# Three additions per unit moved from VectorE to accumulating DMAs

## The diff under test

Each half's h is stored to DRAM once (1 MB). The addition of h to a unit becomes an accumulating DMA on GpSimd's queue that reads h from DRAM and adds it into the unit's slice of the result in SBUF (256 KB, in runs of 64 values). The additions of x and of beta become one accumulating DMA each for a whole half (1 MB each); beta is first written to DRAM as 128 equal rows. The load of x per unit is gone. Later operations of the epilogue move to later steps, and the loops run 24 steps past the last unit in place of 20.

```diff
     xT_d = io["xT"].rearrange("(k p) n -> p k n", p=P)
     adjT_d = io["adjT"].rearrange("b (c t p) (q i) -> b q c p t i", p=P, t=JQ, q=2)
     rows_d = io["rows"]
+    h_t = io["heads"].rearrange("(r t p) d -> p r t d", p=P, t=IT)
 
     with ExitStack() as ctx:
         def sb(name, shape, dt=F32):
...
         att = sb("att", [P, 2, IT, D])
         sq = sb("sq", [P, IT, E])
         scrap_h = sb("scrap_h", [P, 4 * D], BF16)
-        xr = sb("xr", [P, 2, IT, E])
         s_head = sb("s_head", [P, 2, IT])
         m_head = sb("m_head", [P, IT])
         r_head = sb("r_head", [P, IT])
...
                 src = rows_d[r, h * IT:(h + 1) * IT, :].rearrange("t i -> (t i)").partition_broadcast(P)
                 sp.dma_start(sbc[:, slot, :], src).then_inc(sbc_in[slot], 16)
 
-            def load_residual(k):
-                h, slot = k % H, k % 2
-                if k >= 2:
-                    sp.wait_ge(z_made, k - 1)
-                sp.dma_start(xr[:, slot, :, :], x_t[:, k // H, :, h * E:(h + 1) * E]).then_inc(xr_in[slot], 16)
+            def store_h(r):
+                sp.wait_ge(hs_copied, r * IT + IT)
+                b, q = r // 2, r % 2
+                sp.dma_start(h_t[:, r, :, :], hs[:, b % 2, q * IT:(q + 1) * IT, 0:D]).then_inc(h_stored[q], 16)
 
             def store_out(r):
                 sp.wait_ge(fin_made, r + 1)
...
                 sp.dma_start(dst, src.partition_broadcast(P)).then_inc(gamma_in, 16)
             load_x(8)
             load_x(9)
+            sp.wait_ge(gamma_in, 48)
+            sp.dma_start(io["beta_rows"], beta_bc[:]).then_inc(beta_in, 16)
             store_rows(0)
             load_s(0)
             load_s(1)
             store_rows(1)
+            store_h(0)
+            store_h(1)
             for n in range(NQ + TAIL):
                 k, c = n // 4, n % 4
                 b, m = n // QB, n % QB
...
                     load_x((b + 1) * 8 + m // 2 + 1)
                 if b + 2 < B and m in (14, 16):
                     load_x((b + 2) * 8 + m // 2 - 7)
-                if c == 2 and 0 <= k - 1 < U:
-                    load_residual(k - 1)
                 if b + 1 < B and m in (20, 28):
                     store_rows((b + 1) * 2 + (m == 28))
-                if n % 16 == 0 and n >= 32:
-                    store_out((n - 32) // 16)
+                if b + 1 < B and m in (15, 23):
+                    store_h((b + 1) * 2 + (m == 23))
+                if n % 16 == 6 and n >= 38:
+                    store_out((n - 38) // 16)
             sp.wait_ge(out_stored[0], B * 16)
             sp.wait_ge(out_stored[1], B * 16)
 
...
                     pool.wait_ge(xor_made, 16 * (r - 2) + 12 + c + 1)
                     pool.wait_ge(m_checked, 4 * (r - 2) + c + 1)
                 pool.dma_start(m8[:, r % 2, c * JQ:(c + 1) * JQ, :], adjT_d[r // 2, r % 2, c]).then_inc(m_in[r % 2][c], 16)
+
+            def add_h(k):
+                r, h = k // H, k % H
+                pool.wait_ge(att_made, k + 1)
+                pool.wait_ge(h_stored[r % 2], (r // 2 + 1) * 16)
+                pool.dma_start(att_of(k), h_t[:, r, :, h * E:(h + 1) * E], accum_op=ALU.add)\
+                    .then_inc(h_added[k % 2], 16)
+
+            def add_x(r):
+                pool.wait_ge(norm_step, 4 * r + 4)
+                pool.dma_start(att[:, r % 2, :, :], x_t[:, r, :, :], accum_op=ALU.add).then_inc(x_added[r % 2], 16)
+
+            def add_beta(r):
+                pool.wait_ge(x_added[r % 2], (r // 2 + 1) * 16)
+                if r == 0:
+                    pool.wait_ge(beta_in, 16)
+                src = io["beta_rows"].unsqueeze(1).to_broadcast([P, IT, D])
+                pool.dma_start(att[:, r % 2, :, :], src, accum_op=ALU.add).then_inc(beta_added[r % 2], 16)
 
             def head_mean(k):
                 pool.wait_ge(s1_made, k + 1)
...
             pool.wait_ge(consts_set, 3)
             for n in range(NQ + TAIL):
                 k, c = n // 4, n % 4
-                if c == 0 and k + 4 < U:
+                if c == 2 and k + 4 < U:
                     load_mask(k // H + 1, k % H)
-                if c == 1 and 0 <= k - 2 < U:
+                if c == 0 and 0 <= k - 2 < U:
+                    add_h(k - 2)
+                if c == 3 and 0 <= k - 2 < U:
                     head_mean(k - 2)
-                if c == 1 and 0 <= k - 3 < U:
+                if c == 2 and 0 <= k - 3 < U:
                     head_scale(k - 3)
                 if n % 16 == 12 and n >= 28:
-                    row_scale((n - 28) // 16)
+                    add_x((n - 28) // 16)
+                if n % 16 == 15 and n >= 31:
+                    add_beta((n - 31) // 16)
+                if n % 16 == 2 and n >= 34:
+                    row_scale((n - 34) // 16)
             pool.wait_ge(met_done, 1)
             pool.partition_all_reduce(broken_all[:], broken[:, 6:7], P, RMAX).then_inc(viol_step, 1)
             pool.wait_ge(viol_step, 1)
...
                 act.wait_ge(hp_made, t + 1)
                 if b >= 2:
                     act.wait_ge(hb_made, (b - 1) * 8)
-                    act.wait_ge(o_made, (b - 2) * UB + (H if m < IT else UB))
+                    act.wait_ge(h_stored[m // IT], (b - 1) * 16)
                     act.wait_ge(lc_made, (b - 1) * 2)
                 act.activation(hs[:, b % 2, m, :], hp[:, t % 2, 0:HL], ACT.Copy).then_inc(hs_copied, 1)
 
...
                 b, m = n // QB, n % QB
                 if n < NQ:
                     signs(n)
-                if c == 0 and 0 <= k - 3 < U:
+                if c == 2 and 0 <= k - 3 < U:
                     squares(k - 3)
                 high = builds_ago(n, 2, 3)
                 if high:
...
                 dve.scalar_tensor_tensor(out=att_of(k), in0=u_sb[:, :, 0:E], scalar=0.0, in1=over_e(rden[:, k, :]),
                                          op0=ALU.max, op1=ALU.mult).then_inc(att_made, 1)
 
-            def add_h(k):
-                b, q, h = unit(k)
-                dve.wait_ge(att_made, k + 1)
-                src = hs[:, b % 2, q * IT:(q + 1) * IT, h * E:(h + 1) * E]
-                dve.tensor_tensor(att_of(k), att_of(k), src, ALU.add).then_inc(o_made, 1)
-
             def head_sums(k):
-                dve.wait_ge(o_made, k + 1)
+                dve.wait_ge(h_added[k % 2], (k // 2 + 1) * 16)
                 dve.wait_ge(mean_made, k)
                 dve.reduce_sum(s_head[:, 0, :], att_of(k), AX.X).then_inc(s1_made, 1)
 
...
                 dve.tensor_tensor(att_of(k), att_of(k), over_t(head_of(gamma_bc, k % H)), ALU.mult)\
                     .then_inc(norm_step, 1)
 
-            def add_beta(k):
-                dve.wait_ge(xr_in[k % 2], (k // 2 + 1) * 16)
-                x_k = xr[:, k % 2, :, :]
-                dve.tensor_tensor(x_k, x_k, over_t(head_of(beta_bc, k % H)), ALU.add).then_inc(xb_made, 1)
-
-            def add_x(k):
-                dve.wait_ge(norm_step, k + 1)
-                dve.wait_ge(xb_made, k + 1)
-                dve.tensor_tensor(att_of(k), att_of(k), xr[:, k % 2, :, :], ALU.add).then_inc(z_made, 1)
-
             def row_moments(r, t0, t1):
-                dve.wait_ge(z_made, 4 * r + 4)
+                dve.wait_ge(beta_added[r % 2], (r // 2 + 1) * 16)
                 for t in range(t0, t1):
                     dve.bn_stats(bn_row[:, t, :], att[:, r % 2, t, :]).then_inc(bn_made, 1)
                 dve.wait_ge(r2_made, 2 * r)
...
                 low = builds_ago(n, 2, 3)
                 if low:
                     low_values(*low)
-                if c == 1 and 0 <= k - 2 < U:
-                    add_h(k - 2)
-                if c == 2 and 0 <= k - 2 < U:
-                    centre(k - 2)
-                if c == 3 and 0 <= k - 2 < U:
-                    add_beta(k - 2)
-                if c == 2 and 0 <= k - 3 < U:
-                    normalise(k - 3)
+                if c == 0 and 0 <= k - 3 < U:
+                    centre(k - 3)
+                if c == 0 and 0 <= k - 4 < U:
+                    normalise(k - 4)
                 if n < NQ:
                     keep_signs(n)
                 if c == 0 and 0 <= k - 2 < U:
                     reciprocals(k - 2)
-                if c == 1 and 0 <= k - 2 < U:
+                if c == 3 and 0 <= k - 2 < U:
                     head_sums(k - 2)
-                if c == 1 and 0 <= k - 3 < U:
+                if c == 2 and 0 <= k - 3 < U:
                     square_sums(k - 3)
-                if c == 2 and 0 <= k - 3 < U:
-                    gain(k - 3)
+                if c == 0 and 0 <= k - 4 < U:
+                    gain(k - 4)
                 if n < NQ:
                     other_signs(n)
                 if c == 3 and 0 <= k - 1 < U:
...
                     attend(k - 2)
                 if c == 1 and k < U:
                     check_mask(k)
-                if c == 2 and 0 <= k - 3 < U:
-                    add_x(k - 3)
                 if builds(n):
                     scaled_values(*builds(n))
```

(24 more changed lines are left out.)

## The computation

```python
h = jnp.einsum('bnd,hde->bhne', nodes_embed, W)
...
dst = jnp.einsum('bhij,bhje->bhie', attention, h) + bias[None, :, None, :]
out = jax.nn.relu(dst) + h
mu = out.mean(axis=-1, keepdims=True)
var = out.var(axis=-1, keepdims=True)
out = (out - mu) / jnp.sqrt(var + EPS) * ln_gamma[None, :, None, :] + ln_beta[None, :, None, :]
...
x = _layernorm(x + out)
```

## Baseline

| what | value |
|---|---|
| time, median of 3 (lowest to highest) | 1557.23 us (1556.56 to 1558.07) |
| the profiled execution's own time, its span | 1558.4 us, 1556.2 us |
| VectorE (DVE) busy | 1422.1 us, 91% of the span |
| ScalarE (ACT) busy | 1263.9 us, 81% |
| TensorE (PE) busy | 1250.1 us, 80% |
| GpSimd (POOL) busy | 359.9 us, 23% |
| first masking operation starts, last ends | 63.85 us, 1510.5 us |

### Its profile

The page is one execution under the profiler, slowest core; times in us unless marked ns, Lnnn a source line. Parts: engine busy times, 40 slices in busy tenths (PEclk is TensorE's granted clock), DMA queues, the critical chain, the costliest instruction groups (busy, mean ns, idle before and its releaser), DMA issues.

```text
span 1556.2 us, 73181 instructions
## 1 busy us (share of the span) xinstructions
PE 1250.1 (80%) x33296; PEld 1205.2 (77%) x33296; DVE 1422.1 (91%) x2286; ACT 1263.9 (81%) x1393; POOL 359.9 (23%) x294
## 2 busy tenths in 40 slices
PE   3499878978698887978889886888969797787970
PEld 2499877978697886978779786888869797777970
DVE  1599999999999999999999999999999999999995
ACT  1799988889788987989889897888979898787940
POOL 1002222222213212222312321222231322221221
PEclk9799998999899998999999999998989999898995
DMA  9325444454354544455345445445435443533111
GB/s 155 60 67 95 72 75 81 91 111 70 66 91 64 104 71 78 85 89 105 46 98 96 86 70 94 67 86 111 72 64 93 69 90 66 97 44 77 44 43 35
DMA packets 146307, 123.61 MB, mean 79 GB/s; under 512 B 72256, under 2 KB 136768, under 8 KB 145984
## 3 DMA queue, kind: packets, MB, share of 16 engines
q0 software_dynamic: 33792, 33.56, 25.2%
q1 hardware_dynamic: 111648, 84.10, 17.6%
q10 hardware_dynamic: 544, 1.05, 0.2%
HBM read 202.31 MB, written 17.04 MB: 141 GB/s over the span
## 4 chain that ended last, share of the span: by engine, by line
DVE 56%; issue 22%; POOL 12%; PE 5%; ACT 3%; DMA 1%; SPq 0%; DVEq 0%; POOLq 0%; ACTq 0%
DVE gn L471 14%; DVE gn L476 6%; POOL r_head L321 5%; POOL s_head L318 5%; DVE vh L589 4%; PE acc L721 4%; DVE v L582 3%; DVE att L562 3%; DVE att L522 2%; DVE att L596 2%; DVE xr L557 2%; DVE bn_row L567 2%; ACT s L392 2%; DVE s_head L543 2%; DVE u_sb L506 2%
## 5 line engine op out<-in xcount | busy, mean ns | idle before, releaser
L721 PEld LDWEIGHTS acc<-vh,gn 128*128 128x128 fp8e4 x32768 | 1121.5, 100 | 269.8 <-issue 254.1
L721 PE MATMUL acc<-vh,gn 128*128 128x65 f16 x32768 | 1137.9, 197 | 236.4 <-DVE gn L476 129.3
L392 ACT ACTIVATE s<-sbc,lc 128x1024 int8<-128x1024 f32 x1024 | 1087.9, 1142 | 127.8 <-DVE gn L471 126.5
L471 DVE TENSOR_TENSOR gn<-s,m 128x2048 uint16<-128x2048 uint16 x256 | 311.5, 1217 | 7.6 <-ACT s L392 7.6
L476 DVE TENSOR_TENSOR gn<-gn,m 128x2048 uint16<-128x2048 uint16 x256 | 312.4, 1220 | 2.4
L312 POOL TENSOR_SCALAR m_head<-s_head 128x8 f32<-128x8 f32 x64 | 19.6, 307 | 888.3 <-DVE s_head L534 887.6
L321 POOL TENSOR_TENSOR r_head<-s_head,exponent 128x8 f32<-128x8 f32 x64 | 138.7, 2167 | 5.3
L703 PE MATMUL hp<-wa,xT 128*128 128x264 f32 x448 | 126.5, 405 | 0.3 <-ACT hs L359 0.2
L318 POOL TENSOR_SCALAR s_head<-s_head 128x8 f32<-128x8 f32 x64 | 106.2, 1659 | 25.5 <-DVE s_head L543 24.8
L547 DVE TENSOR_TENSOR att<-att,r_head 128x512 f32<-128x512 f32 x64 | 44.1, 688 | 57.5 <-POOL r_head L321 57.5
L582 DVE TENSOR_TENSOR v<-hb,er 128x520 f32<-128x520 f32 x128 | 84.0, 698 | 8.5
(11 more groups left out here) (53 smaller groups left out, 633.8 us busy)
## 6 DMA issues: line engine op xcount, KB each, us to landing
m<-in_adjT POOLq DMA_DIRECT2D x64, 512.0 KB, 8.8
sbc<-scratch_rows SPq DMA_DIRECT2D x64, 512.0 KB, 6.5
xr<-in_x SPq DMA_DIRECT2D x64, 256.0 KB, 5.7
out<-att SPq DMA_DIRECT2D x16, 1024.0 KB, 5.0
xT<-in_xT SPq DMA_DIRECT2D x56, 256.0 KB, 3.0
gn<-in_xT ACTq DMA_DIRECT2D x2, 512.0 KB, 5.2
gn<-in_xT SPq DMA_DIRECT2D x2, 512.0 KB, 22.1
wa<-in_W SPq DMA_DIRECT2D x2, 128.0 KB, 6.6
```

Of the source, the lines that this page charges most:

```text
L392: ins = act.activation(s8[:, n % S_SLOTS, j, :], sbc[:, k % SBC_SLOTS, :], ACT.Sign, bias=nd, scale=-1.0)
L471: dve.tensor_tensor(u16(gn[:, n % GN_SLOTS, 0, :, :]), u16(s8[:, n % S_SLOTS, :, :]), u16(mask_of(n)), ALU.bitwise_and).then_inc(and_made, 1)
L721: ins = pe.matmul(out[:, f * E1:(f + 1) * E1], mask, vh[:, h, j, f, part, :], start=(j == 0 and it % 3 == 0 and f == 0 and part == 0), sto ...
```

## A guess before measuring

VectorE was taken to set the pace, 95.6% busy; relieved, three close engines would need 20.7 us a unit. 1557 - 122 + 25 = 1460 us, brought to 1470 by waits for late transfers; range 1432 to 1565 in 8 cases of 10.

## On the chip

The edit saved 2.8% of the run time.

The changed kernel takes 1512.34 us (median of four executions, 1509.21 to 1525.95) against 1557.16 us for the kernel before on the same chip: a ratio of 0.9724, 95% interval 0.9672 to 0.9776. It is faster by 2.8%; 5.6% was forecast.

The account below looks back on a forecast made before the run.

Parts of the forecast that it names:

- The gain from VectorE: Steady part: 131 us of additions and most of a 57.5 us wait leave VectorE, saving 1.9 us a unit, 122 us.
- The end: Kernel end, nothing overlapping: the last unit waits for h, x and beta transfers in turn, costing some 25 us more.
- The price of the traffic: Steady part: some waits of VectorE for late transfers raise the time from 1460 to 1470 us.
- Averages over different halves: Steady part: average needs per unit, VectorE 19.5 us, ScalarE 19.6, TensorE 19.2; coupled, 20.7 us expected.
- The way to the other side: GpSimd's queue: h additions 9 us, x or beta 17, 93 us of work per 90 us half; about 1625 us; slower 0.25.

## Looking back

### Why the prediction was wrong

The forecast was 1470 us, 1432 to 1565; the kernel took 1512.34. The time is inside that range and the direction was right, but the gain, 45 us, is about half of the 87 us that were forecast.

Main cause: the added DMA traffic makes TensorE stand still in the middle of its matmuls, because its instruction loads start late. TensorE, no longer VectorE, now holds most of the chain of work that ended last: 54% in place of 5%. The same VectorE operations took 1421.65 us with the new transfers left out and 1504.26 us with all of them running into tiles that nobody reads and nobody waits for. In these runs TensorE's idle time without a releaser ("issue" in the profile) was 80.7 and 159.6 us; in the change it is 155.4 us.

The steady part below lies between the starts of the first and the last masking operation on VectorE; a half is half a graph, four units.

**The gain from VectorE: right, somewhat small.** The prediction took 131 us of additions and most of a 57.5 us wait off VectorE and expected a unit to shorten by 1.9 us, 122 us in all. With the transfers left out the steady part fell from 1444.2 to 1303.1 us, 141 us or 2.2 us a unit. The wait fell to 2.0 us.

**The end: right.** It expected some 25 us more, from the last unit's h, x and beta landing in turn. Measured: 27.3 us (75.5 less 48.2); with the transfers left out the end took 48.1 us. VectorE's order at the end shows the last half's row moments held up by x and beta:

```profile
1503.65 1.41 DVE L579 BATCH_NORM_STATS2 bn_row<-att 128x6 f32<-128x256 f32 x4 [19.04 <-DMA att<-scratch_beta]
```

**The price of the traffic: the step that failed.** The prediction put it as "some waits of VectorE for late transfers in the steady part bring it to 1470", 10 us. It looked for the price only in VectorE's waits and gave TensorE none. Measured in the profiled executions, the steady part is 80.6 us longer with the transfers than without (1383.7 against 1303.1), 70.4 of them also when nobody waits for a transfer. Of the 80.6 us TensorE spends 60.4 idle. The other 20.1 are its busy time, 1202.8 us in place of 1182.7. By estimate some 13 of these are the clock: the granted clock stood at the lower of its two levels, 1.2 GHz, for 112.5 us of the steady part in place of 71.4, falling each time after TensorE had been idle, and 1612 matmuls in place of 997 ran there at 57 ns each, where the others take 35. With the 80.6 us the sum closes: -141.1 + 80.6 + 27.3 and 0.7 at the start is -32.5 us, the difference of the two spans (1523.7 and 1556.2). The profiled execution after took 13.6 us more than the median, so the median execution pays somewhat less.

**Averages over different halves: no harm to the sum.** The prediction also took TensorE's need as one average, 19.2 us a unit. The first half of each graph carries the next graph's projections, the second does not. Before, a first half in the middle took 95.7 us and a second 88.6; after, 96.4 and 83.2 (means over six graphs). With the transfers left out they took 88.6 and 78.0, together 20.8 us a unit, next to the 20.7 that the prediction worked with. These rows are one pair of halves, first before, then after, where the first half is the longest of its trace (length; busy PE, PEld, DVE, ACT, POOL; clock, DMA share, GB/s):

```profile
786.00:881.60 95.60, 80.45 (x1990) 76.27 (x1987) 91.02 (x146) 82.08 (x96) 23.71 (x18) 0.93 0.48 88
881.60:970.00 88.40, 74.21 (x2179) 72.66 (x2176) 84.97 (x138) 75.88 (x79) 21.79 (x18) 0.98 0.46 78
```

```profile
760.00:859.00 99.00, 82.72 (x2137) 78.72 (x2136) 84.21 (x135) 77.86 (x91) 31.73 (x24) 0.97 0.65 99
859.00:943.00 84.00, 72.04 (x2103) 70.62 (x2104) 78.16 (x126) 77.68 (x84) 31.38 (x24) 0.98 0.80 141
```

In the first half VectorE has 7 us less to do, but such halves take no less time on average: its gain was all given back. TensorE has 83 us of work there, and the gaps come on top. A second half kept 5 us.

**The way to the other side: did not occur.** It was that the queue itself fills, with 9 us for an h addition and 17 for x or beta. They land 5.6, 11.4 and 10.4 us after their issue, and the queue holds 51.2% of the engines. Nor did VectorE's own waits for transfers matter much: the kernel that waits for the new transfers took some 15 us more than the one that runs them unawaited (ratios of 0.9724 and 0.9629 to the kernel before).

**What the gaps are.** That the traffic causes them is shown: adding it to the kernel before, which keeps its three VectorE additions and loses only its load of x, raised the idle time from 79.8 to 159.8 us. That they are late instruction loads is shown by the times in the traces. The instruction queue moves packets of 16,384 bytes. In the change 103 of TensorE's 106 idle stretches put down to issue, 145.5 of 155.4 us, end 1.15 to 1.75 us after such a packet has landed; a moment drawn at random lies so in 12 cases of 100. With the transfers left out it is 45 of 54 stretches, 53.5 of 80.7 us. The packets ahead of these stretches take as long in both kernels (median 0.95 and 0.96 us), so they land late because they start late. In the change, in the 3 us before such a packet starts, the 16 DMA engines are full (the packets' recorded times add up to 105% of that time, GpSimd's queue alone to 78%); before the other instruction packets they are 39% busy.

The spacing fits: the gaps recur 127 matmuls, with their weight loads some 254 instructions, apart. The Trainium skill, page "Runtime: NRT & Kernel Launch", section "Instruction fetch mechanics", says that an engine's instruction memory is refilled by the engine's own DMA queue in blocks of 16 KiB or 256 instructions; the size of the packets and the spacing agree. The same section calls the cost of crossing a block "mostly hidden"; on TensorE it was not, with 145.5 us of idle time behind such packets.

**What stays open.** No run changed the instruction stream alone, or told whether the number of these transfers' packets, their bytes or their issue on GpSimd does the harm.

### What to carry to other kernels

Moving work from a full engine to the DMA queues is not free where nobody waits for the transfers: TensorE, with a weight load and a matmul every 33 ns (128 in 4.24 us), can stand still under the load. Before counting on TensorE's slack, look at its idle time put down to issue in the middle of runs without a semaphore, and at whether it still has slack once the busy engine is relieved. Look at the DMA engines in bursts of a few us, not at their mean share. And consider moving only what the traffic allows: with h alone by DMA, and x and beta left out, TensorE's idle was 124.8 us in place of 159.6. A kernel that moves h alone and adds x and beta on VectorE was not measured.

### What was unexpected in the hardware

TensorE's gaps grew step by step with the share of GpSimd's queue: 80.7 us at 27.9%, 124.8 at 39.6%, 159.6 at 52.1%. The mean DMA share, 0.73 between 100 and 1400 us of the change, does not show it: the late instruction loads follow stretches of 3 us in which the engines are full. The gaps cost according to who sets the pace: the same traffic lengthened the steady part by 70 us where VectorE was relieved and by 10 us where VectorE was the limit.
